# Attention mixture stage: heads in opposite phases, deviations by a power on GpSimd, queries and keys in two rounded passes

### What does this kernel compute?

```python
sx = jnp.einsum('bsh,ndh->bnsd', x, hl_w) + hl_b[None, :, None, :]
pad = sx == 0
q = jnp.einsum('bnsd,neod->bneso', sx, wq)
k = jnp.einsum('bnsd,nod->bnso', sx, wk)
v = jnp.einsum('bnsd,nod->bnso', sx, wv)
scores = jnp.einsum('bnesd,bntd->bnest', q, k) * d ** 0.5 + causal
att = jax.nn.softmax(scores, axis=-1)
qkv = jnp.einsum('bnest,bntd->bnesd', att, v)
qkv = jnp.where(pad[:, :, None], 0.0, qkv)
...
gs = jax.nn.softmax(jnp.einsum('bnsf,nef->bnse', out, gate_w) + gate_b[None, :, None, :], axis=-1)
mixed = jnp.einsum('bnsed,bnse->bnsd', out.reshape(b, nh, s, ne, d), gs)
hn = layernorm(mixed + resid, ln_g, ln_b)
...
hx = layernorm(hx + fx, fnorm_g, fnorm_b)
```

### What was edited?

First and second scores share the banks in opposite phases: in `opening` heads 0 and 1 take their first scores while heads 2 and 3 take their second ones (of two batches before); in `closing` it is the other way round. Values and transposes move behind `closing`, `qA` to the start of the next step, and the exponentials of heads 0 and 1 get two buffers. The queries' and keys' f32 matmul becomes two passes in rounded f32 (`F32R`): each head's band holds the high part of `sx` in its first 16 rows and the low part in its second 16 (`sB`), so that the weights' high part (`wh`, in both) and low part (`wl`, on the high rows alone) give the product in two passes. The square roots on ScalarE and the reciprocals on VectorE become a power of -0.5 on GpSimd (`inverse`). The ones for the softmax's sum are kept in `v1` and no longer come out of the projection. The diff, cut:

```diff
-        PIECES = {(0, "a"): KX, (0, "b"): KSX, (0, "d"): KK, (1, "a"): KQ, (1, "d"): KQ + 1, (2, "a"): KQ + 2, (2, "d"): KQ + 3, (3, "d"): KV}
-        TOKEN = {(13, "b"): X1, (14, "b"): X2, (15, "a"): X3, (23, "b"): X4}
+        PIECES = {(0, "a"): KX, (0, "b"): KSX, (1, "a"): KQ, (1, "d"): KQ + 1, (2, "a"): KQ + 2, (2, "d"): KQ + 3, (3, "a"): KK, (3, "d"): KV}
+        TOKEN = {(12, "d"): X1, (13, "b"): X2, (14, "b"): X3, (23, "b"): X4}
...
+            pool.wait_ge(s_prep, 6)
+
+            def inverse(v, first, signal, count):
+                mark(pool, s_poolmark)
+                pool.tensor_scalar(v[:, :], v[:, :], 1.0 / DH, 1e-8, ALU.mult, ALU.add).then_inc(first, 1)
+                pool.wait_ge(first, count + 1)
+                mark(pool, s_poolmark)
+                pool.tensor_tensor(v[:, :], v[:, :], mhalf[:, 0:1].broadcast_to((P, GR)), ALU.pow).then_inc(signal, 1)
+
+            pool.wait_ge(s_wh, 1)
+            mark(pool, s_poolmark)
+            pool.tensor_tensor(wl[:, :, :], wqk[:, :, :], wh[:, :, :].bitcast(F32), ALU.subtract).then_inc(s_wl, 1)
+            pool.wait_ge(s_wl, 1)
+            pool.tensor_scalar(wl[:, :, :], wl[:, :, :].bitcast(F32), high, None, ALU.mult).then_inc(s_wl, 1)
+
+            def parts(g):
+                pool.wait_ge(s_qev, g * QP + KSX + 1)
+                mark(pool, s_poolmark)
+                pool.tensor_scalar(sh[:, :], sxT[:, :], low, None, ALU.mult).then_inc(s_sh, 1)
+                pool.wait_ge(s_sh, g + 1)
+                mark(pool, s_poolmark)
+                pool.tensor_tensor(sB[:, :], sh[:, :].bitcast(F32), sxT[:, :], ALU.add).then_inc(s_sB, 1)
+
+            parts(0)
...
+                if has(0) and r % GB == 0 and piece_at(it, r, "a") is not None:
+                    parts(g + 1)
...
+                late = group_at(it, r, has, 10)
+                if late:
+                    pool.wait_ge(s_c, late[0] * LINKS + 13)
+                    inverse(istd, s_var, s_std, late[0])
+                late = group_at(it, r, has, 18)
+                if late:
+                    pool.wait_ge(s_tx, (late[0] + 1) * XL)
+                    inverse(hstd, s_hvar, s_hstd, late[0])
...
-                        m = pe.matmul(pM[:, :], wqk[:, NE if k == KK else k - KQ, :], sxT[:, :], start=True, stop=True)
+                        i = NE if k == KK else k - KQ
+                        pe.wait_ge(s_sB, g + 1)
+                        pe.matmul(pM[:, :], wh[:, i, :], sB[:, :], start=True, stop=False)
+                        m = pe.matmul(pM[:, :], wl[:, i, :], sB[:, :], start=False, stop=True)
+            pe.wait_ge(s_wl, 2)
...
-            def scores(it, r):
-                j, g, b4, gp = it * 8 + r, it * 2 + r // GB, r % GB, r // GB
+            def first_scores(it, r, heads, e):
+                gp, b4 = r // GB, r % GB
                 cols = slice(b4 * P, b4 * P + P)
...
+                for n in heads:
+                    rows = slice(n * HP, (n + 1) * HP)
+                    m = pe.matmul(pS[:, n, e * P:(e + 1) * P], qT[gp][rows, e, cols], kT[gp][rows, cols],
+                                  start=False, stop=(e == NE - 1))
+                return m
+
+            def second_scores(it, r, lag, heads, e):
+                g, gp, b4 = earlier(it, r, lag)
+                cols = slice(b4 * P, b4 * P + P)
+                for n in heads:
+                    rows = slice(n * HP, (n + 1) * HP)
+                    m = pe.matmul(pS[:, n, e * P:(e + 1) * P], kT[gp][rows, cols], qA[(r - lag) % 2][rows, e, :],
+                                  start=False, stop=(e == NE - 1))
+                return m
+
+            FIRST, LAST = (0, 1), (2, 3)
+
+            def opening(it, r, has):
+                j, g = it * 8 + r, it * 2 + r // GB
+                if has(0):
+                    if has(2):
+                        pe.wait_ge(s_exp, 2 * j - 3)
+                    elif has(1):
+                        pe.wait_ge(s_max, 2 * j - 1)
+                    for n in FIRST:
+                        mask(causal, n)
+                if has(2):
+                    pe.wait_ge(s_max, bound(2 * j, 2 * B))
+                    if not has(0):
+                        pe.wait_ge(s_exp, 2 * j - 4)
+                    for n in LAST:
+                        mask(causalT, n)
+                if has(0) and r % GB == 0:
                     pe.wait_ge(s_qev, g * QP + KV)
                 for e in range(NE):
...
+                    if has(0):
+                        m = first_scores(it, r, FIRST, e)
+                    if has(2):
+                        m = second_scores(it, r, 2, LAST, e)
+                if has(0) or has(2):
+                    m.then_inc(s_s, 1)
+
+            def closing(it, r, has):
                 j = it * 8 + r
...
+                if has(1):
+                    pe.wait_ge(s_max, bound(2 * j + 1, 2 * B))
+                    if not has(0):
+                        pe.wait_ge(s_exp, 2 * j - 3)
+                    for n in FIRST:
+                        mask(causalT, n)
+                if has(0):
+                    if has(2):
+                        pe.wait_ge(s_exp, 2 * j - 2)
+                    elif has(1):
+                        pe.wait_ge(s_max, 2 * j)
+                    for n in LAST:
+                        mask(causal, n)
+                if has(1):
+                    pe.wait_ge(s_qa, j)
+                for e in range(NE):
+                    if has(1):
+                        m = second_scores(it, r, 1, FIRST, e)
+                    if has(0):
+                        m = first_scores(it, r, LAST, e)
+                if has(0) or has(1):
+                    m.then_inc(s_s, 1)
 
             def body(it, r, has):
                 j, g, gp = it * 8 + r, it * 2 + r // GB, r // GB
-                if has(0):
-                    scores(it, r)
+                opening(it, r, has)
                 through_pM(it, r, has, "a")
-                if has(2):
...
                 at = group_at(it, r, has, 24)
                 if at:
                     pe.wait_ge(s_tev, count_of(at[0], X4))
...
+                closing(it, r, has)
                 through_pM(it, r, has, "b")
-                if has(1):
-                    scores_T(it, r)
+                if has(2):
+                    g2, gp2, b2 = earlier(it, r, 2)
+                    if b2 == 0:
+                        pe.wait_ge(s_qev, g2 * QP + QP)
+                    pe.wait_ge(s_exp, 2 * j - 2)
+                    ge(pe, s_om, j - 2)
+                    for n in range(NH):
+                        e = exT[0][:, r % 2, n, :] if n in FIRST else exT[1][:, n - 2, :]
+                        m = pe.matmul(pO[n * HP:(n + 1) * HP, :], v1[gp2][:, b2, n * HP:(n + 1) * HP], e, start=True, stop=True)
+                    m.then_inc(s_pv, 1)
+                through_pM(it, r, has, "d")
                 if has(0):
                     pe.wait_ge(s_max, 2 * j + 2)
                     for e in range(NE):
                         m = pe.transpose(pT[:, e, :], mx[:, e, :], ident[:, :])
                     m.then_inc(s_t, 1)
-                through_pM(it, r, has, "d")
...
+            act.activation(wh[:, :, :], wqk[:, :, :], ACT.Copy).then_inc(s_wh, 1)
+            act.wait_ge(s_prep, PREP)
...
+                elif k == KK:
+                    act.activation(kT[gp][:, :], pM[:, :], ACT.Identity, bias=minus).then_inc(s_qev, 1)
+                elif k == KV:
+                    act.activation(heads_of(v1[gp]), heads_of(pM[:, :].rearrange("p (b n) -> p b n", n=P)), ACT.Copy).then_inc(s_qev, 1)
                 else:
-                    dst = kT[gp][:, :] if k == KK else v1[gp][:, :, :].rearrange("p b n -> p (b n)") if k == KV else qT[gp][:, k - KQ, :]
-                    act.activation(dst, pM[:, :], ACT.Copy).then_inc(s_qev, 1)
...
+                if has(2):
+                    act.wait_ge(s_s, 2 * j + 1)
+                    ge(act, s_pv, j - 2)
+                    act.activation(exT[1][:, :, :], pS[:, 2:4, :], ACT.Exp, scale=SCALE).then_inc(s_exp, 1)
...
+                if has(1):
+                    act.wait_ge(s_s, 2 * j + 2)
+                    act.activation(exT[0][:, (r - 1) % 2, :, :], pS[:, 0:2, :], ACT.Exp, scale=SCALE).then_inc(s_exp, 1)
                 through_pM(it, r, has, "b")
-                if has(1):
-                    act.wait_ge(s_sT, j)
...
                 through_pM(it, r, has, "d")
-                at = group_at(it, r, has, 10)
-                if at:
-                    act.wait_ge(s_c, at[0] * LINKS + 13)
-                    act.activation(istd[:, :], istd[:, :], ACT.Sqrt, bias=epsc[:, 0:1], scale=1.0 / DH).then_inc(s_std, 1)
-                at = group_at(it, r, has, 18)
-                if at:
-                    act.wait_ge(s_tx, (at[0] + 1) * XL)
-                    act.activation(hstd[:, :], hstd[:, :], ACT.Sqrt, bias=epsc[:, 0:1], scale=1.0 / DH).then_inc(s_hstd, 1)
...
+            for t in v1:
```

(168 more changed lines are left out.)

### What does the profiler show before the change?

How to read it: one execution, slowest core, us unless ns; L and a number is a source line. 1 busy time by engine, 2 the same in 40 slices (tenths; PEclk the granted TensorE clock), 3 DMA queues, 4 the chain that set the end, 5 groups by cost and what they waited for, 6 DMA issues and landing times. The chain is left out here.

```text
span 2240.3 us, 48003 instructions
## 1 busy us (share of the span) xinstructions
PE 1988.9 (89%) x17971; PEld 1330.8 (59%) x17971; DVE 1240.0 (55%) x2010; ACT 1058.7 (47%) x2528; POOL 613.6 (27%) x1292
## 2 busy tenths in 40 slices
PE   3999999999999869999749999998499998988984
PEld 2777777777777658887624655555144554544542
DVE  4666656566566445554452333333445776766775
ACT  1565556555566533333223444444144554545554
POOL 1344334343343300000911333333001112121214
PEclk6999999999999979999657999999599999999995
DMA  2000000000000010000000000000000000000000
GB/s 78 20 11 11 10 19 10 10 10 10 19 0 1 1 39 1 0 0 0 1 0 1 2 0 0 0 0 2 0 1 2 2 4 5 7 4 7 4 6 15
DMA packets 17324, 17.51 MB, mean 8 GB/s; under 512 B 11568, under 2 KB 13776, under 8 KB 17168
## 3 DMA queue, kind: packets, MB, share of 16 engines
q1 hardware_dynamic: 17168, 15.43, 2.4%
HBM read 13.32 MB, written 2.10 MB: 7 GB/s over the span
## 5 line engine op out<-in xcount | busy, mean ns | idle before, releaser
L461 PE MATMUL pc<-cv_h,cv_ws 128*128 128x512 f32 x2112 | 558.7, 410 | 10.2 <-POOL cv_h L337 10.2
L461 PEld LDWEIGHTS pc<-cv_h,cv_ws 128*128 128x128 f32 x2112 | 387.5, 192 | 110.2 <-POOL cv_h L334 9.4
L1893 DVE TENSOR_REDUCE mx_mx<-mx_pS 128x8 f32<-128x1024 f32 x128 | 150.7, 1219 | 71.8 <-PE mx_pS L1618 70.2
L638 DVE SCALAR_TENSOR_TENSOR cv_h<-pa,cv_h 128x512 fp32r<-128x512 f32 x256 | 164.6, 683 | 40.1 <-ACT cv_h L526 40.1
L805 PE MATMUL ml_p<-ml_z1s,ml_w2s 128*128 128x512 f32 x768 | 179.8, 393 | 0.0
L805 PEld LDWEIGHTS ml_p<-ml_z1s,ml_w2s 128*128 128x128 f32 x768 | 144.2, 189 | 29.5
L526 ACT ACTIVATE cv_h<-pa 128x512 fp32r<-128x512 f32 x256 | 137.8, 588 | 49.5 <-PE pa L415 32.5
L540 ACT ACTIVATE tok<-pt 128x128 f32<-128x128 f32 x448 | 117.7, 280 | 80.5 <-PE pt L427 80.5
L320 POOL CAST cv_h<-cv_h 128x508 fp32r<-128x508 f32 x64 | 38.9, 607 | 416.0 <-DVE cv_h L638 416.0
L1748 ACT ACTIVATE mx_exT<-mx_pS 128x1024 f32<-128x1024 f32 x128 | 124.1, 1021 | 51.1 <-PE mx_pS L1633 51.0
L533 ACT ACTIVATE tok<-pc,cv_bc 128x512 f32<-128x512 f32 x112 | 77.1, 689 | 119.5 <-PE pc L461 119.5
(11 more groups left out here) (275 smaller groups left out, 3950.4 us busy)
## 6 DMA issues: line engine op xcount, KB each, us to landing
cv_xw<-x SPq DMA_DIRECT2D x16, 512.0 KB, 3.5
out<-tok SPq DMA_DIRECT2D x16, 128.0 KB, 2.0
weights<-mlp_w SPq DMA_DIRECT2D x1, 1024.0 KB, 8.0
feat<-w SPq DMA_DIRECT2D x1, 512.0 KB, 6.0
feat<-w SPq DMA_DIRECT2D x2, 256.0 KB, 6.8
weights<-masks SPq DMA_DIRECT2D x1, 512.0 KB, 3.6
weights<-ffq SPq DMA_DIRECT2D x1, 320.0 KB, 3.8
weights<-mlp_w SPq DMA_DIRECT2D x1, 256.0 KB, 5.1
```

The costliest lines, as they stand in the source:

```text
L461: m = pe.matmul(pc[:, b, :], ws[:, a, first_tap[kind] + k, :], src[k][:, c], start=(at == 0), stop=(at == total - 1))
L638: dve.scalar_tensor_tensor(phases0(buf, LO, q), windows0(q), 0.0, phases0(buf, HI, q).bitcast(F32), ALU.max, ALU.subtract).then_inc(s_a0fr ...
L1893: dve.tensor_reduce(mx[:, :, :].rearrange("p e (n c) -> p n e c", c=HP)[:, ns, :, DH], pS[:, ns, :].rearrange("p n (e t) -> p n e t", e=NE ...
```

### How long did it take before?

| | us |
|---|---|
| median of 3 runs (lowest to highest) | 2246.06 (2243.89 to 2250.18) |
| profiled execution, its own time | 2242.05 |
| its span | 2240.3 |
| busy in the span: TensorE / VectorE / ScalarE / GpSimd | 1988.9 / 1240.0 / 1058.7 / 613.6 |
| busy time of TensorE weight loads | 1330.8 |

### Did it help?

Change in run time: -0.91%.

| | before | after |
|---|---|---|
| median of 5 runs, us | 2246.84 (2243.89 to 2250.18) | 2228.04 (2220.73 to 2232.33) |
| ratio (95% interval) | | 0.9909 (0.9887 to 0.9931) |
| profiled execution / its span, us | 2242.05 / 2240.3 | 2222.69 / 2220.9 |
| busy VectorE / ScalarE / GpSimd, us | 1240.0 / 1058.7 / 613.6 | 1236.5 / 1009.3 / 765.9 |

A forecast was written before the change was run, and what follows sets the result against it. The prediction took TensorE to bound the last stage's steps, until VectorE's chain comes up. Savings of 48 + 25 + 5 less 18 us given back made 60 us, for a forecast of 2185 us, between 2155 and 2218.

The forecast's parts named there:

- TensorE bounds the stage: Last stage, 8.78 us steps: TensorE, busy 92 of 100 us, sets the step until VectorE's chain of maximum, transposes, queries comes up.
- 48 us from the pieces: Last stage's 80 query and key matmuls: two rounded passes take 0.53 us instead of 1.13 us each, saving about 48 us.
- 25 us from the phases: Last stage's causal masks: most of their 30.8 us wait for exponentials goes as maximum and exponential run side by side.
- 5 us from the square roots: ScalarE: square roots, 16 table loads of 1.28 us and the exponentials' reloads go, mostly off the path, saving 5 us.
- 18 us given back: Losses: little VectorE slack, low parts before GpSimd's mixture (about 1 us in 16 groups), preparation about 4 us longer; 18 us.
- The strongest way to no gain: Last stage: VectorE's strict order holds up each closing's maximum by 1.3 us; step stays near 8.8 us, kernel about 2250 us.

### Why was the prediction right in direction and three times too large?

**The main cause.** The opposite phases, together with the powers, gave about 40 us: with both but without the rounding the kernel took 2206.7 us against 2246.4 before, and the powers alone changed nothing (ratio 1.0005). The rounding, added to that, lost 21 us again (2228.0 us), because its low parts stand in GpSimd's queue together with the affine ahead of the mixture. The mixture's result comes late to VectorE's centring, this holds up the next maximum, and TensorE waits 1.3 to 1.8 us ten times, once in four steps; three times in the profiled execution the clock fell to its lower level behind that wait, which made the step 2.8 us longer still. Moving the affine behind the mixture, and nothing else, cut these waits to 0.4 us or less and brought 2194.1 us, 34 us less.

- *TensorE bounds the stage, so what leaves its queue shortens the step.* Only half right. The pieces, the query and key matmuls, did get shorter. But with the old order of the scores the same rounding brought 5.5 us (2240.9 us), while the masks waited longer for the exponentials (54.1 us of idle time against 38.2). The reading that fits both: TensorE's work and the round trip over maximum and exponential were both near the limit, and shortening one alone does little.
- *48 us from the pieces.* Too large. The prediction took a piece's busy time, 1.13 us, for what it holds up the queue. From its start to the next matmul's a piece took 1.06 us (ahead of the values) or 0.95 us (ahead of the masks) in the kernel before, 0.96 us without the rounding and 0.57 us with it. Against the kernel without the rounding that is 0.39 us a piece, 31 us for 80; of those 12.6 us appear in the time once the affine is moved (2194.1 against 2206.7 us without the rounding, where the affine still stood ahead).
- *25 us from the phases, most of a 30.8 us wait; the masks keep their cost.* The mechanism was right, but about 40 us came, with the powers in. The wait ahead of the first masks went (38.2 to 7.3 us of idle time, without the rounding). The masks did not keep their cost: a wait for the second exponential had parted them into twice eight of 0.41 us each, while sixteen together take 0.43 us, and their busy time fell from 82.8 to 60.3 us. New waits for the maximum (8.2 us ahead of the transposes and 4.1 us ahead of the masks) took some of that back.
- *5 us from the square roots.* Nothing: the kernel before with the powers alone took 2248.5 us, against 2249.0 without them on the same chip.
- *18 us given back, because GpSimd makes the low parts before the mixture and the next maximum moves by about 1 us in each of 16 groups.* This is the step that failed, by its size. The chain was named rightly, but it was reckoned without the affine that also stands ahead of the mixture and without the clock, and TensorE's own wait for the low parts (15.8 us in the change) was put at nothing. The three gains were put at 78 us in all; by the runs they are about 71 (31 + 40 + 0). 19 came, so about 52 us were given back: 34 by the affine's place alone, and most of the other 18 in the wait for the low parts, still 15.0 us with the affine moved. That the total of the gains came out near 78 is luck: 48 was too large and 25 too small.
- *The strongest way to no gain: each closing waits for a held-up maximum.* That is the mechanism that struck, in one closing of four with 1.7 us instead of in all with 1.3 us.

What stays open: which of the 34 us are the waits themselves and which the clock. In the two profiled executions the steps differ by 18.9 us, while 16 us less waiting for the maximum (24.5 to 8.5) and three falls of 2.8 us would make 24; the rest of the 34 us no trace shows, as executions of the change differ by 12 us among themselves and those with the affine moved by 16. The phases without the powers, and the moved affine without the rounding, were not run.

### What carries over to other kernels?

When work moves to an engine that is mostly idle, look at what stands behind it in that engine's queue, and follow its consumers until one ends in a wait of the bound engine: GpSimd was busy 46 of 100 us, and still two instructions of 0.65 us in the wrong place cost 34 us, waits and clock together. Where a stage has both full work on one engine and a round trip of nearly the same length, break the round trip first; here taking work off the engine alone brought 5.5 us of some 30, and showed up as waiting. A wait that splits a run of small matmuls can cost twice: the wait itself, and the overlap that the two halves lose. Parts of a combined change are worth timing singly: here one part carried it, one did nothing measurable, and one cost time as it was placed.

### What did the runs show of the hardware?

- A VectorE instruction with two operands in SBUF can stop for a GpSimd one. The same 128x16 product took VectorE 0.17 us in the kernel before, with nothing of GpSimd beside it. The changed kernel, and below it the one with the affine moved:

```profile
1919.40 2.11 POOL L1501 TENSOR_TENSOR mx_prod<-mx_raw,mx_wg 128x1024 f32<-128x1024 f32 x1
1920.17 1.37 DVE L1969 TENSOR_TENSOR mx_gt<-mx_gt,mx_gtot 128x16 f32<-128x16 f32 x1
```

```profile
1916.94 1.27 POOL L1506 TENSOR_TENSOR mx_half<-mx_prod 128x512 f32<-128x512 f32 x1 [0.18 <-POOL mx_prod L1501]
...
1917.49 0.74 DVE L1969 TENSOR_TENSOR mx_gt<-mx_gt,mx_gtot 128x16 f32<-128x16 f32 x1
```

Each time it ends 0.03 us behind GpSimd's product; with half of the low part on ScalarE as well it meets the end of a shorter one and takes 0.20 us. The Trainium skill's page "SBUF — State Buffer", section "Who interferes with whom", states that a VectorE instruction with two SBUF inputs contends with a GpSimd instruction that reads SBUF, and calls the port pair that they share an exclusive lock; the trace agrees. So moving GpSimd's work in time changes which VectorE instruction grows.
- Eight 32x32 matmuls of 512 columns (bf16, the masks) took TensorE 0.41 us, and sixteen with no wait between them 0.43 us.
- A power on GpSimd takes 2.9 to 3.1 us for only 128x16 elements, against 0.2 us for a multiply and add of the same size just ahead of it.
- A multiply by a scalar for each partition (128x512, 1.57 us) took GpSimd longer than a sum of two tensors of that size (1.26 us).
